# Two quantized attention stages joined into one pipeline, context preparation moved into the load, unread matmuls in norms and fills

### What does this kernel compute?

```python
# block 0: _fq rounds to 8 bits: clip(round(v / delta) + zp, 0, 255) - zp, times delta
def _attn(x, ctx, ...):                       # 16 heads of 8
    q, k, v = heads(x @ wq), heads(ctx @ wk), heads(ctx @ wv)
    attn = softmax(einsum(_fq(q), _fq(k)) * 8 ** -0.5)
    return einsum(_fq(attn), _fq(v)) @ wo + bo
h1 = _ln(x, ln1_g, ln1_b); x = _attn(h1, h1, a1...) + x          # self, 128 keys
h2 = _ln(x, ln2_g, ln2_b); x = _attn(h2, context, a2...) + x     # cross, 77 keys
h3 = _ln(x, ln3_g, ln3_b); a, g = split(h3 @ ff_w1 + ff_b1); x = a * gelu(g) @ ff_w2 + ff_b2 + x
# block 1: x + cross attention(ln(x), ln(context)), 8 heads
# block 2: cross attention of ln(x) and ln(context), 16 heads, + x; then a silu feed-forward
# block 3: cross attention of x and the raw context, 16 heads, + x; then a layer norm
```

### Which lines change?

`quant_attention`, called twice, becomes `quant_attentions`, one loop over 128 sequences, of which the first 64 are self and the last 64 cross attention. The statistics of `x` for the second half are turned into deviations inside the loop, in two parts. The keys of a sequence become contiguous in `kbd` in both stages; each spreading DMA writes four pieces a partition in place of one. The bias addition moves to the end of an iteration's work on GpSimd. `prepare_context` disappears; its work is in `load`, in which ScalarE and GpSimd share the normalization. Matmuls whose result nobody reads are put into the norms that remain and into the run-up of the later cross attentions.

```diff
+def busy_work(nc, T, bank, n):
+    for _ in range(n):
+        nc.tensor.matmul(bank[:, 0:3 * ROWS_T], T['identb'][:, :], T['sel8'][:, :], start=True, stop=True)
...
-def quant_attention(nc, T, c):
+def quant_attentions(nc, T, stages):
...
-    T0, T1 = -11, B + 6
+    NI, NGRP = 2 * B, B // 2
+    T0, T1 = -11, NI + 6
+    CHAINS = ((40, 0, 32), (72, 32, 64))
...
         def k_rows(b, j):
-            rows = kbd[KR * j:KR * j + KR, b // 4 % SLOTS, :, :]
-            if own:
-                return rows.rearrange("p i (s m) -> p i s m", s=4)[:, :, b % 4, :]
-            return rows.rearrange("p i (m s) -> p i m s", s=4)[:, :, :, b % 4]
+            cols = of(b).COLS
+            return kbd[KR * j:KR * j + KR, b // 4 % SLOTS, (b % 4) * cols:(b % 4 + 1) * cols]
...
                 for i in range(HPG):
-                    sp.dma_start(kbd[i:125 + i:4, s, i, :], kT[i:125 + i:4, g % 2, :]).then_inc(*s_kbd[s].up(16))
+                    spread = kbd[i:125 + i:4, s, 0:4 * c.COLS].rearrange("p (r x) -> p r x", r=4)
+                    sp.dma_start(spread[:, :, i * c.M:(i + 1) * c.M],
+                                 kT[i:125 + i:4, g % 2, 0:4 * c.M].rearrange("p (r m) -> p r m", r=4)
+                                 ).then_inc(*s_kbd[s].up(16))
...
-            nc.gpsimd.memset(vz[:, :, :, :], 0.0).then_inc(*s_vclear.up())
-            nc.gpsimd.memset(less[:, :], -HALF_ONE).then_inc(*s_vclear.up())
             pool.wait_ge(*s_shift.at(1))
             for t in range(T0, T1):
+                if t in (-7, 2):
+                    nc.gpsimd.memset(vz[t > 0][:, :, :, :].rearrange("p s r x -> p (s r x)").bitcast(F32),
+                                     0.0).then_inc(*s_vclear.up())
+                if t == 1:
+                    nc.gpsimd.memset(less[:, :], -HALF_ONE).then_inc(*s_vclear.up())
+                if (g := group_at(t, -7)) is not None and g + SLOTS >= NGRP // 2 and g < NGRP // 2:
+                    pool.wait_ge(*s_R2.at(8 * (g + 1)))
+                    nc.gpsimd.memset(kbd[:, g % SLOTS, 0:4 * stages[1].COLS], 0.0).then_inc(*s_zero.up())
...
-                b = t + 2
-                if inside(b) and b % 2 == 0:
-                    xs = X[:, b * D:(b + 2) * D].rearrange("p (k d) -> p k d", k=2)
-                    pool.wait_ge(*s_xn.at(b + 2))
-                    nc.gpsimd.tensor_tensor(xs, xs, row(c.bias).unsqueeze(1).broadcast_to([128, 2, D]),
-                                            ALU.add).then_inc(*s_xb.up())
...
+                b = t + 2
+                if inside(b) and b % 2 == 0:
+                    xs = X[:, (b % B) * D:(b % B + 2) * D].rearrange("p (k d) -> p k d", k=2)
+                    pool.wait_ge(*s_xn.at(b + 2))
+                    nc.gpsimd.tensor_tensor(xs, xs, row(of(b).bias).unsqueeze(1).broadcast_to([128, 2, D]),
+                                            ALU.add).then_inc(*s_xb.up())
...
                 b = t - 5
                 if inside(b):
                     dve.wait_ge(*s_x.at(b + 1))
-                    nc.vector.bn_stats(stats[:, b * 6:(b + 1) * 6], X[:, b * D:(b + 1) * D])
+                    h = b % B
+                    nc.vector.bn_stats(stats[:, h * 6:(h + 1) * 6], rows_of(b)).then_inc(*s_st.up())
+                for i, (at, first, end) in enumerate(CHAINS):
+                    if t == at:
+                        dve.wait_ge(*s_st.at(s_st.total - s_st.base))
+                        variances(first, end)
+                    if t == at + 2:
+                        dve.wait_ge(*s_rs.at(i + 1))
+                        dve.wait_ge(*s_xn.at(end))
+                        shifts(first, end)
...
 def cross(nc, T, c):
...
+                if t < 0:
+                    busy_work(nc, T, ST[1][:, 1, :], 4)
...
 def norm_of(nc, T, name, stats, mean, rstd, scratch, n):
...
+        @block.tensor
+        def _(pe):
+            busy_work(nc, T, bank, 36)
...
 def load(nc, T, x, ctx, packed):
...
+            for j in range(JOBS):
+                if j >= NB:
+                    pe.wait_ge(s_e, j - NB + 1)
+                transposes(j, j % NB)
...
+            for j in range(JOBS):
+                n = JOBS + j
+                pe.wait_ge(s_na, j + 1)
+                pe.wait_ge(s_np, 1 + min(j + 1, JOBS))
...
+                transposes(j, n % NB)
...
+            for j in range(JOBS + 1):
+                if j < JOBS:
+                    for t in tiles(j)[0:2]:
+                        last = nc.scalar.activation(cN[:, t, :], cN[:, t, :], ACT.Identity, scale=crs[:, t:t + 1],
+                                                    bias=csh[:, t:t + 1])
+                    last.then_inc(s_na, 1)
+                if j > 0:
+                    a, b = job_cols(j - 1)
+                    act.wait_ge(s_t, JOBS + 1 + j)
+                    nc.scalar.activation(T['chT'][:, a:b], PT[(JOBS + j - 1) % NB][:, 0:b - a],
+                                         ACT.Copy).then_inc(s_e, 1)
+            deviation(1, var[:, B:2 * B], rstd[:, :])
...
 def program(nc, x, ctx, packed, out):
...
         load(nc, T, x, ctx, packed)
-        norm_stats(nc, T, "norm1")
-        quant_attention(nc, T, Quant("self0", N, 'L0q1', None, 'a1_wq', 'a1_wk', 'a1_wv', 'a1_wo', 'L0_xattn_ln1_',
-                                     'L0_xattn_a1_bo'))
-        norm_stats(nc, T, "norm2")
-        prepare_context(nc, T)
-        quant_attention(nc, T, Quant("cross0", MC, 'L0q2', T['ctxT'], 'a2_wq', 'a2_wk', 'a2_wv', 'a2_wo',
-                                     'L0_xattn_ln2_', 'L0_xattn_a2_bo'))
+        quant_attentions(nc, T, (
+            Quant(T, N, 'L0q1', None, 'a1_wq', 'a1_wk', 'a1_wv', 'a1_wo', 'L0_xattn_ln1_', 'L0_xattn_a1_bo'),
+            Quant(T, MC, 'L0q2', T['ctxT'], 'a2_wq', 'a2_wk', 'a2_wv', 'a2_wo', 'L0_xattn_ln2_', 'L0_xattn_a2_bo')))
+        sb('ctxA', [128, FLAT])
         norm_stats(nc, T, "norm3")
```

More of the change, by code:

```diff
@@ L73, with __init__ @@
 class Quant:
-    def __init__(self, name, keys, key, ctx, wq, wk, wv, wo, ln, bias):
-        self.name, self.M, self.key, self.ctx = name, keys, key, ctx
+    def __init__(self, T, keys, key, ctx, wq, wk, wv, wo, ln, bias):
+        self.M, self.own, self.ctx = keys, ctx is None, ctx
         self.wq, self.wk, self.wv, self.wo, self.ln, self.bias = wq, wk, wv, wo, ln, bias
-def quant_attention(nc, T, c):
-    M, own = c.M, c.ctx is None
-    NG, KR, HPG = 4, 32, 4
[L85 to L89, removed]
+        self.scale, self.unscale, self.wv_scale, self.dw = (T[key + n] for n in ('_c', '_ic', '_wv', '_dw'))
+        self.chunks = (0, N, 2 * N, 3 * N) if self.own else CHUNKS
+        self.NCH = len(self.chunks)
+        self.RT = N if self.own else ROWS_T
+        self.COLS = 4 * keys
+        self.VW = 640 if self.own else self.NCH * D
+def quant_attentions(nc, T, stages):
+    NG, KR, HPG = 4, 32, 4
     SLOTS, PARTS = 3, 5
-    scale, unscale, wv, dw = (T[c.key + n] for n in ('_c', '_ic', '_wv', '_dw'))
-    X, mean, rstd, stats = T['x'], T['mean'], T['rstd'], T['stats']
+    X, mean, rstd, stats, var = T['x'], T['mean'], T['rstd'], T['stats'], T['scratch']
     mat, vec, row, consts = T['mat'], T['vec'], T['row'], T['consts']
-    T0, T1 = -11, B + 6
+    NI, NGRP = 2 * B, B // 2
+    T0, T1 = -11, NI + 6
+    CHAINS = ((40, 0, 32), (72, 32, 64))
     es = ExitStack()
@@ L145, in quant_attention @@
         s_vz = [sem(f"v_spread{i}") for i in range(SLOTS)]
+        s_vzc = [sem(f"v_spread_by_dma{i}") for i in range(SLOTS)]
+        s_zero = sem("k_zeroed")
+        s_st, s_var, s_lnv, s_rs = sem("stats_found"), sem("variances"), sem("log_of_variances"), sem("deviations")
         s_S, s_mx, s_hi, s_mp = sem("scores"), sem("max_found"), sem("max_high_parts"), sem("max_parts")
@@ L156, in inside, with stage, of, of_group @@
         def inside(b):
-            return 0 <= b < B
+            return 0 <= b < NI
+        def stage(b):
+            return b // B
+        def of(b):
+            return stages[b // B]
+        def of_group(g):
+            return stages[4 * g // B]
         def mixed(n):
-            return 0 <= n < B + 3
+            return 0 <= n < NI + 3
         def group_at(t, first):
             g = (t + first) // 4
-            return g if (t + first) % 4 == 0 and 0 <= g < B // 4 else None
+            return g if (t + first) % 4 == 0 and 0 <= g < NGRP else None
         def x_group(t):
@@ L179, in rounded_slot, with rows_of, chain_before, v_spread @@
             return ((t + 6) // 4 + (t + 6) % 4) % 2
+        def rows_of(b):
+            return X[:, (b % B) * D:(b % B + 1) * D]
+        def chain_before(b):
+            return 0 if b < B else 1 + sum(b - B >= first for t, first, end in CHAINS[1:])
+        def v_spread(g):
+            s = g % SLOTS
+            own = sum(of_group(h).own and h % SLOTS == s for h in range(g + 1))
+            if of_group(g).own:
+                return s_vz[s].at(own)
+            return s_vzc[s].at(96 * sum(not of_group(h).own and h % SLOTS == s for h in range(g + 1)))
```

(120 more changed lines are left out.)

320 lines of the change are left out of this document (137 added, 183 removed).

### Where does the old version spend its time?

How to read it: one execution, slowest core, us unless ns; L and a number is a source line. 1 busy time by engine, 2 the same in 40 slices (tenths; PEclk the granted TensorE clock), 3 DMA queues, 4 the chain that set the end, 5 groups by cost and what they waited for, 6 DMA issues and landing times. The chain is left out here.

```text
span 1992.6 us, 76551 instructions
## 1 busy us (share of the span) xinstructions
PE 1818.8 (91%) x30742; PEld 1385.4 (70%) x30742; DVE 1270.3 (64%) x3256; ACT 1238.1 (62%) x2186; POOL 857.1 (43%) x1831
## 2 busy tenths in 40 slices
PE   0899999967999999699979997999999997999997
PEld 0477777753777777466657775788887675888886
DVE  5599999864688886655447775565664001567665
ACT  0498898853687887332347774566665432677776
POOL 1588888724688886311012222222221221234333
PEclk9999999975799998699979998899999997999999
DMA  6000000000000000000000000000000000011111
GB/s 209 10 9 11 9 9 12 6 2 9 9 11 12 11 11 8 1 0 0 1 1 3 3 3 2 12 13 12 10 11 9 1 0 4 12 26 28 23 28 32
DMA packets 81791, 29.03 MB, mean 15 GB/s; under 512 B 64944, under 2 KB 77296, under 8 KB 81328
## 3 DMA queue, kind: packets, MB, share of 16 engines
q1 hardware_dynamic: 79872, 20.60, 4.7%
q10 hardware_dynamic: 1584, 3.71, 0.5%
HBM read 10.42 MB, written 4.19 MB: 7 GB/s over the span
## 5 line engine op out<-in xcount | busy, mean ns | idle before, releaser
L989 POOL TENSOR_TENSOR cross_kbd<-cross_kT,consts 128x308 f32<-128x308 f32 (+1 forms) x192 | 117.6, 615 | 533.0 <-PE cross_T L747 526.7
L742 PE MATMUL cross_T<-cross_qT,cross_kbd 32*103 32x128 f32 (+1 forms) x4096 | 321.4, 285 | 0.3
L735 PE MATMUL cross_S<-cross_kbd,cross_qT 32*128 32x308 f32 (+1 forms) x1536 | 278.6, 439 | 6.3 <-DVE cross_mx L1030 4.9
L742 PEld LDWEIGHTS cross_T<-cross_qT,cross_kbd 32*103 32x103 f32 (+1 forms) x4096 | 237.5, 160 | 1.9 <-ACT cross_mT L873 0.8
L1052 DVE TENSOR_REDUCE cross_mx<-cross_S 128x8 f32<-128x616 f32 (+1 forms) x192 | 132.8, 691 | 138.3 <-PE cross_S L735 138.3
L735 PEld LDWEIGHTS cross_S<-cross_kbd,cross_qT 32*128 32x128 f32 x1536 | 119.4, 188 | 117.6 <-issue 112.0
L1030 DVE TENSOR_REDUCE cross_mx<-cross_S 128x8 f32<-128x616 f32 (+1 forms) x192 | 132.3, 689 | 87.8 <-PE cross_S L735 84.8
L779 PE MATMUL cross_O<-cross_E,cross_vz 103*32 103x128 f32 (+1 forms) x5120 | 183.8, 280 | 2.6 <-DVE cross_o L1066 2.6
L1208 PE MATMUL L_ff_H<-L_ff_hT,L_ff_w 128*128 128x512 f32 x384 | 173.6, 602 | 0.0
L860 ACT ACTIVATE cross_E<-cross_T 103x768 f32<-103x768 f32 (+1 forms) x192 | 141.3, 736 | 41.5 <-PE cross_T L747 37.1
L368 ACT ACTIVATE self_E<-self_T,qc 128x1024 f32<-128x1024 f32 x128 | 135.6, 1110 | 38.5 <-PE self_T L220 38.5
(11 more groups left out here) (237 smaller groups left out, 4698.2 us busy)
## 6 DMA issues: line engine op xcount, KB each, us to landing
out<-cross_z SPq DMA_DIRECT2D x15, 256.0 KB, 2.4
cross_vz<-cross_vf SPq DMA_DIRECT2D x64, 38.5 KB
self_kbd<-self_kT SPq DMA_DIRECT2D x64, 32.0 KB, 1.8
cross_kbd<-cross_kT SPq DMA_DIRECT2D x64, 19.2 KB, 1.8
mats<-in_mats ACTq DMA_DIRECT2D x1, 1216.0 KB, 8.7
cross_vz<-cross_vf SPq DMA_DIRECT2D x32, 26.0 KB
cross_vz<-cross_vf SPq DMA_DIRECT2D x32, 25.5 KB
L_ff_w<-in_L_ff_w ACTq DMA_DIRECT2D x3, 256.0 KB, 15.5
```

The costliest lines, as they stand in the source:

```text
L735: last = nc.tensor.matmul(S[:, g, 0:COLS], q_of(b, j), k_of(b, j), start=True, stop=True)
L742: nc.tensor.matmul(ST[u][0:RT, g, t * N:(t + 1) * N], k_of(b, j)[:, c0:c0 + RT], q_of(b, j), start=(t == 0), stop=False, skip_group_check= ...
```

### What were the times without the change?

| what | value |
|---|---|
| median time of 3 runs | 1987.95 us |
| profiled execution: its own time, its span | 1994.59 us, 1992.6 us |
| busy over the span: PE, DVE, ACT, POOL | 91%, 64%, 62%, 43% |
| mean granted TensorE clock | 0.935 |
| granted clock at 480 to 520 us (fill of the quantized cross stage) | 0.50 |
| granted clock at 1230 to 1260 us (fill of the third cross attention) | 0.50 |
| granted clock at 1670 to 1690 us (fill of the last cross attention) | 0.50 |

### What was expected?

TensorE was taken to bound the place where the change acts. The terms summed as 1988 - 74 + 4 - 30 - 4 = 1884 us, with the moved bias addition at 0; range 1848 to 1918 us.

### What happened to the run time?

Change in run time: -2.7%.

The changed kernel takes 1933.9 us (median of 4 runs, 1931.5 to 1936.2) against 1990.2 us for the kernel before, run along with it (4 runs): a ratio of 0.973, 95% interval 0.969 to 0.977. That is 56 us less, where 104 us less was forecast.

A forecast was written before the change was run, and what follows sets the result against it.

The forecast's parts named there:

- contiguous keys, minus 30 us: Cross stage: cheaper key and score matmuls could save up to 0.9 of 4.7 us a sequence; about half counted, minus 30.
- the joint, minus 74 us: Between self and cross stage: 150 us hold 75 to 76 us of work at the steady rates; one pipeline removes 74.
- the load, plus 4 us: Context statistics, transposes and evacuations move into the load, ending near 50 us; the 6.5 us memset comes later: net plus 4.
- the unread matmuls, minus 4 us: They keep the clock up in fills now at 0.50, but wait for room in three norms: net minus 4.

### Why was the prediction wrong, and where it was right?

**The main cause of the 56 us.** The change pays by what no longer stands between the self and the cross stage. With the context preparation in the load but two separate loops the kernel takes 1961.6 us, 24 us below the kernel before on that chip; as one loop it takes 1933.9 us, another 28 us (the two times are from different series; the joined loop with interleaved keys, 1935.7 us on the chip of the two loops, is 26 us below them). ScalarE copies each sequence's sums once, and in the traces the last such copy of the self stage and the first of the cross stage were 72.4 us apart, then 43.7 us, then 5.4 us. The contiguous keys (1935.7 us without them) and the unread matmuls (1933.3 us without them) add nothing. The moved bias addition was not tried alone; the self half keeps its period, the time from one sequence to the next, at 5.31 us before and after.

**Failed: contiguous keys, minus 30 us.** The change lays each cross sequence's keys, interleaved by four before, side by side. The prediction took the cheaper key matmuls as a gain, at half, since the other engines were "over 80% busy". The matmuls did become cheaper, 73 to 54 ns of busy time for a key matmul and 215 to 152 ns for a score matmul, but the period of the cross half (the 64 cross-attention sequences) stayed: 4.79 us before, 4.78 us after. The error was to read 82% busy on GpSimd as room. In the changed kernel, at 85%, its instructions stand one behind the other, 67 ns apart in the mean, and in 140 us it waits 1.4 us for other engines. With interleaved keys TensorE paces the cross half (busy 139.96 of 140 us), and adding the bias on 8 of 128 columns only, which takes work off GpSimd and leaves out the rest of the bias, changes nothing (4.79 us with and without). With contiguous keys GpSimd does: 4.78 us, and 4.50 us with the bias on 8 columns. That kernel takes 1909.9 us, and 11.4 of the 23.5 us its loop saves in the trace come from a drain (the last eleven sequences) at the full clock and not from the period. The two limits lay within 0.01 us of each other, so neither relief alone shortens the 4.79 us.

**Mis-sized: the joint, minus 74 us.** As one profiled execution of each shows it, the two stages became 62 us shorter. The prediction charged the joined loop with two steady rates and no loss at the seam, the place in the loop where self passes into cross attention. There is one: 16 sequences behind the seam take 86.1 us where 16 x 4.78 = 76.5 us were due, as the granted clock falls to 0.50 twice; they took 87.5 us in the kernel before, so of that slow stretch, which the 74 us counted as gone, nearly all is still there. Besides, the seven VectorE operations that turn the first 32 sequences' statistics into variances inside the loop make one iteration 8.6 us, 3.5 us over the sixteen sequences around it, and the drain takes 3.6 us more than before. The changed kernel's windows at the seam (us; busy us and instructions of PE, PEld, DVE, ACT, POOL; clock; DMA):

```profile
430.00:435.00 5.00, 4.55 (x98) 2.90 (x87) 3.32 (x8) 3.29 (x7) 4.59 (x8) 1.00 0.03 7
435.00:440.00 5.00, 3.98 (x66) 3.20 (x67) 3.59 (x9) 3.67 (x6) 4.33 (x12) 0.68 0.08 15
...
465.00:470.00 5.00, 2.85 (x70) 2.48 (x73) 3.43 (x11) 3.16 (x7) 3.44 (x10) 0.76 0.14 15
470.00:475.00 5.00, 5.00 (x65) 3.45 (x60) 2.75 (x8) 3.10 (x5) 2.60 (x9) 0.50 0.06 9
```

Ahead of the first fall TensorE waits 1.2 us for a chain that starts with a 1.1 us memset of key buffers on GpSimd; ahead of the second it waits 2.4 us for VectorE, which is busy with the variances. That these waits cause the falls is not shown: with the variances spread over seven iterations the clock fell all the same, once, at 440 us, and that kernel's 1922.1 us came from a drain at full clock. Why it falls where it does stays open.

The Trainium skill, "TensorE: Matmul & The Clock Gate", section "What's actually happening", says that the throttled clock is the default state and that activity releases it. The rows agree as far as that goes: the 0.50 stretches begin in the windows with TensorE at 3.98 and 2.85 of 5 us.

**Mis-sized: the load, plus 4 us.** Next to nothing came of it. The loop does begin some 9 us later, with its first normalization at 50.7 us where GpSimd's memset had begun at 41.75 us, but without that 6.5 us memset in front of the rows the first sum copy comes at 78.5 us against 78.6; in the traces of the six other kernels with this load it comes at 78.6 to 81.3 us.

**Mis-sized: the unread matmuls, minus 4 us.** They are worth nothing: without them the kernel takes 1933.3 us, the same. They hold the clock (1.00 against 0.50 in the run-up of the next cross attention), and they make the first norm 4.5 us longer, which is as much as the last cross attention gains (4.6 us). The stretch behind the quantized stages took 1197.5 us against 1195.3 in the kernel before, but it takes 1197.9 us without the unread matmuls, so these 2 us are not theirs; what they are is open.

With the terms as measured (joint, load, keys, unread matmuls, and the 2 us left open) the sum is 1988 - 62 + 0 + 0 + 0 + 2 = 1928 us, and the kernel takes 1933.9 us. The terms come from single profiled executions, and that of the kernel before took 1994.6 us; it varied by 15 us from run to run. From 1994.6 us the same sum is 1935 us.

### What carries over to other kernels?

An engine can be full at 85% busy, as GpSimd was here: look at its timeline for gaps that something ended, and count its instructions, before its busy share is taken as room. Where several engines stand near their limit, price a relief by the next one, and if relieving one engine changes nothing, relieve the second along with it before calling the first idea useless. A join between two loops is worth what stands in the gap less what its seam costs, and the seam has to be priced too: buffer clearing, statistics and a clock that falls.

### What did the runs show of the hardware?

Keys at every fourth bf16 element cost TensorE more than contiguous ones, at the full clock: 73 against 54 ns of busy time a key matmul (they are the weights there), 215 against 152 ns a score matmul of 308 columns (they are the moving operand). With the keys of the changed kernel put back interleaved it was 73 and 215 ns again. The Trainium skill, "SBUF — State Buffer", section "Door 1: The DMA port swizzle", lets bf16 be strided by up to 8 elements for free; here a step of four was not free, and the measurement decides.

A GpSimd operation next to a VectorE one took up to three times as long. The last subtraction of the logarithm's parts takes 0.23 us in one iteration and 0.65 us in another, in which VectorE's rounding of probabilities runs beside it (changed kernel's timeline):

```profile
591.74 0.23 POOL L534 TENSOR_TENSOR quant_mp<-quant_lr,quant_mp 128x16 bf16<-128x16 f32 x1
...
596.91 0.65 POOL L534 TENSOR_TENSOR quant_mp<-quant_lr,quant_mp 128x16 bf16<-128x16 f32 x1
596.92 0.55 DVE L583 TENSOR_SCALAR quant_pr<-quant_p 103x768 f16<-103x768 f32 x1
```

With the bias addition cut to 8 columns that addition still took 0.58 us in the mean where it had taken 0.92; since the subtraction of as many elements takes 0.23 us, most of what is left of it is probably waiting, which no run shows apart. The Trainium skill, "SBUF — State Buffer", section "Who interferes with whom", says that the port pair which VectorE and GpSimd share is held for a whole instruction and that the other one blocks. The trace agrees in so far as the slow subtraction ends at 597.56 us, 0.09 us after VectorE's instruction; that the ports are the cause was not tested.
